# Sixteen registers per load in place of eight, on three engines, while a count matrix is built

## The chip, the cores and the metric

The kernel runs on one core of a Trainium2 chip. The metric is the device time of one execution in microseconds, the median of several runs on a chip.

## What is computed

The reference is four graph networks one after the other over the same 6250 nodes and 100000 edges, each on a normalized and clamped copy of the node rows `x` and added back to them. The third of them (`L2`) has three layers of this form:

```python
def _sage_layer(x, src, dst, Wl, Wr, bias, n_nodes):
    msg_sum = jax.ops.segment_sum(x[src], dst, num_segments=n_nodes)
    cnt = jax.ops.segment_sum(jnp.ones((src.shape[0], 1), x.dtype), dst, num_segments=n_nodes)
    mean = msg_sum / jnp.maximum(cnt, 1.0)
    return mean @ Wl + x @ Wr + bias
...
x = x + _L2_gnn_ref(h, edge_index, L2_gnn_W_agg, L2_gnn_W_root, L2_gnn_b)
```

The edges are sorted by `dst`. The other networks are a single such layer (`L0`), one with a product over each node's edges (`L1`) and three attention layers (`L3`).

## The kernel before

The program is written per engine, with semaphores between the engines. It runs eight passes over the edges (`k` 0 to 7). The edges lie in 784 tiles of 128; a pass takes them in 98 groups of 8 tiles. POOL gathers the source rows of a group from a table in DRAM (`RO<-table`, L967), PE multiplies each gathered tile by a one-hot matrix (L1455, `edge_pass`), and DVE adds the products into `acc` (L1934, `add_group`).

Pass 2 is the first layer of `L2`. Beside its groups it builds a matrix of counts, how many edges run from each node to each node, so that layers two and three (`k` 3 and 4) are dense products without gathers. The matrix is built by windows of 8 destination nodes, 784 of them. A step takes one tile of edges and one window; since the edges are sorted, 784 + 784 - 1 = 1567 steps cover every pair that meets. The steps start with group 9, some 17.6 to a group. A step is:

- DVE, `mask_step` (L2048, L2049): two comparisons make two masks of the tile, one over 128 source digits, one over 392 columns of the window. There are slots for eight steps (`RING`), so DVE waits until PE has done step `i` - 7. DVE writes out the order itself: up to six masks ahead of a group's additions (`LEAD`), the others between its eight additions.
- PE, `adjacency_step` (L1434, L1435): a matmul of 4 columns opens the bank of the next window, and one of 392 columns adds the tile's counts into the bank of the window. It waits for the masks (L1433) and for the eviction of the bank's last window. PE does all steps of a group after the group's own matmuls.
- ACT, `evacuations` (L1118): when the last step of a window is done, it copies the window's 392 columns to one of two slabs in `H`. After each 8 windows SP stores the slab to DRAM (`adjacency<-H`, L828, 1.6 MB, 98 of them), and ACT waits before it writes over a slab that is still being stored.

Which tile and which window a step has, and after which step a window is done, depends on the data. DVE works it out in the groups before (`plan_steps`, `plan_evacuations`) and leaves three rows of 16-bit integers in `G`: `tile_row`, `window_row` and `done_row`. The engines load these rows to registers, `LOAD_REGS` values at a time, where an index of a step or a window is a multiple of `LOAD_REGS`:

```python
if w % LOAD_REGS == 0:                                    # ACT, L1109
    s.load(done_regs, done_row[:, w:w + LOAD_REGS])
    steps_done = [s.snap(r, min_val=1, max_val=STEPS) for r in done_regs]
...
if i % LOAD_REGS == 0:                                    # PE, L1424
    pe.load(window_regs, window_row[:, i:i + LOAD_REGS])
    window_of[:] = [pe.snap(r, min_val=0, max_val=WINDOWS - 1) for r in window_regs]
...
if i % LOAD_REGS == 0:                                    # DVE, L2043
    v.load(tile_regs, tile_row[:, i:i + LOAD_REGS])
    tile_at[:] = [v.snap(r, min_val=0, max_val=ET - 1) for r in tile_regs]
```

Two other loads of registers read rows of 32-bit integers: DVE loads the 8 places of a group's additions (`seg0_row`, L1919), and ACT loads 4 places, or 1 for the last chunk, where it copies sums (`rank0_row`, L1066). The change does not touch them.

Of the kernel before, what the change touches and what calls it, by code (L numbers as in the profile page):

```python
# [73 lines left out]
SLABW = 64  # L74
SLABS = WINDOWS * WN // SLABW
SLAB_WORDS = NT * SLABW
LOAD_REGS = 8
BANKS = 4
FIRST_BANK = 3
PLAN_FROM = 2  # L80
# [12 lines left out]
def build(nc, a, out):  # L93
    ds = bass.ds
    with ExitStack() as ctx:
# [923 lines left out]
        def _(s):  # L1019
# [81 lines left out]

            done_regs = [s.alloc_register(f"done{j}") for j in range(LOAD_REGS)]

            def evacuations():
# [3 lines left out]
                for w in range(WINDOWS):  # L1108
                    if w % LOAD_REGS == 0:  # L1109
                        s.load(done_regs, done_row[:, w:w + LOAD_REGS])  # L1110
                        steps_done = [s.snap(r, min_val=1, max_val=STEPS) for r in done_regs]
                    if w % WN == 0 and w // WN >= 2:
                        s.wait_ge(slabs_moved, 16 * (w // WN))
                    s.wait_ge(stepped, steps_done[w % LOAD_REGS])
                    at = w % (2 * WN) // WN * SLAB_WORDS + w % WN * WN
# [147 lines left out]
        def _(pe):  # L1263
# [155 lines left out]

            window_regs = [pe.alloc_register(f"window{j}") for j in range(LOAD_REGS)]  # L1420
            window_of = []

            def adjacency_step(i):
                if i % LOAD_REGS == 0:  # L1424
                    pe.load(window_regs, window_row[:, i:i + LOAD_REGS])
                    window_of[:] = [pe.snap(r, min_val=0, max_val=WINDOWS - 1) for r in window_regs]
                now = window_of[i % LOAD_REGS]
                to = pe.snap(now % BANKS * 512 + FIRST_BANK * 512, min_val=FIRST_BANK * 512,
                             max_val=(FIRST_BANK + BANKS - 1) * 512)
                opened = pe.snap((now + 1) % BANKS * 512 + FIRST_BANK * 512 + MASKW,  # L1430
                                 min_val=FIRST_BANK * 512 + MASKW, max_val=(FIRST_BANK + BANKS - 1) * 512 + MASKW)
                pe.wait_ge(evacuated, pe.snap(now + AHEAD - 2, min_val=AHEAD - 2, max_val=WINDOWS + AHEAD))
                pe.wait_ge(masked, i + 1)  # L1433
                mm(PS[:, ds(opened, 4)], ones_bf[:], zeros_bf[:, 0:4], start=True, stop=True)  # L1434
                mm(PS[:, ds(to, MASKW)], lo_slot(i), mask_slot(i), start=False, stop=True,  # L1435
                   skip_group_check=True).then_inc(stepped, 1)
# [1072 lines left out]
```

## Time and profile before

| | us |
|---|---|
| median of 3 timed runs (8637.08 to 8640.74) | 8638.06 |
| the profiled execution | 8641.34 |
| its span, first to last instruction | 8639.6 |
| busy in the span: PE | 5378.8 |
| DVE | 5186.5 |
| POOL | 4858.9 |
| ACT | 1736.3 |
| the stage with the count matrix, 2386 to 3955 us of the span | 1569 |

The profile is of one execution. An engine is its datapath; the stream of instructions that feeds it (its sequencer, marked by a q behind the engine) has records of its own, and what only the stream does, such as loading registers, is not counted as busy. PEld is PE's loading of weights. "idle" is time of the datapath, put down to what ended it; "issue" there is time in which it waited for nothing that the profile shows but its own stream.

### The profile page before, as it was taken

The numbers are of one execution on the slowest core, as the hardware profiler recorded it, in microseconds if no ns is written. First come the engines' busy times: TensorE is split into PE (matmuls) and PEld (weight loads), VectorE is DVE, ScalarE is ACT, GpSimd is POOL, SyncE is SP. The second block draws the span as 40 slices with busy tenths as digits, with TensorE's granted clock in tenths as the row PEclk, the third lists the DMA queues.
The fourth block names the chain that finished last, engine by engine and source line by source line (L and its number), as shares of the span: only waits on it lengthen the run. The fifth ranks groups of instructions, "written<-read, shape, count | busy, mean of one in ns | idle before, by whom it ended". The sixth has DMA issues, their size and how long they took to land.

```text
span 8639.6 us, 109794 instructions
## 1 busy us (share of the span) xinstructions
PE 5378.8 (62%) x27420; PEld 3473.5 (40%) x27420; DVE 5186.5 (60%) x17135; ACT 1736.3 (20%) x2919; POOL 4858.9 (56%) x5045
## 2 busy tenths in 40 slices
PE   4655556666476676778999987254374552673532
PEld 3444433333333333334444444253342542443532
DVE  6786577777566666662000139685477862697845
ACT  6666644343222222221000000000000000100000
POOL 6777667776544444440000037777677777677774
PEclk8777777777666666668999985575655765656756
DMA  6555467776233333336878852332123321233321
GB/s 182 158 155 156 151 169 202 201 204 190 58 123 133 127 128 128 133 136 228 292 268 305 290 194 79 116 117 58 43 80 116 117 79 37 72 107 107 112 53 33
DMA packets 728941, 1217.37 MB, mean 141 GB/s; under 512 B 109340, under 2 KB 547085, under 8 KB 714832
## 3 DMA queue, kind: packets, MB, share of 16 engines
q1 hardware_dynamic: 552716, 847.76, 29.4%
q0 software_dynamic: 161120, 311.32, 13.9%
q10 hardware_dynamic: 14688, 53.48, 1.6%
q8 instruction: 170, 2.79, 0.1%
q14 instruction: 247, 2.02, 0.1%
HBM read 865.31 MB, written 346.85 MB: 140 GB/s over the span
## 4 chain that ended last, share of the span: by engine, by line
POOL 47%; PE 22%; issue 20%; DVE 7%; DVEq 1%; DMA 1%; ACT 1%; ACTq 0%; SPq 0%; POOLq 0%
POOL RO L997 26%; POOL RO L967 17%; PE PS L1498 12%; PE PS L1435 4%; PE PS L1455 3%; POOL nd L980 2%; POOL at_first L973 2%; PE PS L1434 1%; DVE acc L1934 1%; DVE cut_row L2049 1%; DVE bn L2048 1%; DVE shared L2049 1%; DVEq L2044 1%; POOL acc L1014 0%; PE PS L1345 0%
## 5 line engine op out<-in xcount | busy, mean ns | idle before, releaser
L997 POOL DMA_INDIRECT RO<-table,src_t x2346 | 2245.6, 957 | 2014.1 <-DMA table<-H 1255.6
L967 POOL DMA_INDIRECT RO<-table,src_t x2346 | 2270.8, 968 | 1555.5 <-issue 724.1
L1934 DVE TENSOR_TENSOR acc<-acc,PS 128x128 f32 x3910 | 1105.2, 283 | 1308.6 <-PE PS L1538 756.1
L1538 PE MATMUL PS<-RO 128*128 128x128 f32 x3060 | 683.1, 413 | 1175.1 <-DMA RO<-table,src_t 1154.5
L1538 PEld LDWEIGHTS PS<-RO 128*128 128x128 f32 x3060 | 631.3, 315 | 1220.4 <-DMA RO<-table,src_t 1199.9
L2149 DVE TENSOR_SCALAR RO<-PS,loc_t,shared 128x128 f32<-128x128 f32 x2346 | 950.6, 407 | 0.3
L1455 PE MATMUL PS<-RO 128*128 128x128 f32 x3128 | 637.7, 388 | 397.4 <-DMA RO<-table,src_t 382.4
L1455 PEld LDWEIGHTS PS<-RO 128*128 128x128 f32 x3128 | 608.4, 297 | 484.6 <-DMA RO<-table,src_t 461.3
L1118 ACT ACTIVATE H<-PS 128x392 f32<-128x392 f32 x784 | 385.5, 497 | 1211.9 <-PE PS L1435 1102.7
L2048 DVE TENSOR_SCALAR bn<-work,shared 128x128 bf16<-128x128 int16 x1567 | 426.1, 272 | 310.3 <-PE PS L1435 279.6
L1434 PE MATMUL PS<-work,ones_bf 3*128 3x4 bf16 x1567 | 278.1, 177 | 455.3 <-DVE cut_row L2049 194.6
L1434 PEld LDWEIGHTS PS<-work,ones_bf 3*128 3x128 bf16 x1567 | 149.2, 95 | 892.2 <-issue 886.4
L1611 PEld LDWEIGHTS PS<-als_bf,RO 128*128 128x128 bf16 x7056 | 308.2, 119 | 427.6 <-DVE RO L2331 269.8
L2343 DVE SCALAR_TENSOR_TENSOR H<-iota_row,srchi_t,PS 128x49 f32<-128x49 f32 x2352 | 468.6, 294 | 5.5 <-issue 5.4
L1611 PE MATMUL PS<-als_bf,RO 128*128 128x49 bf16 x7056 | 347.1, 219 | 164.4 <-DVE RO L2331 155.5
L1258 ACT ACTIVATE small<-small 128x49 f32<-128x49 f32 x3 | 0.7, 245 | 2020.6 <-DVE small L2395 2020.6
L1498 PE MATMUL PS<-GT,H 128*128 128x512 f32 (+1 forms) x966 | 394.1, 565 | 1.8 <-DMA GT<-adjacency 1.8
L1498 PE MATMUL PS<-GT,acc 128*128 128x512 f32 (+1 forms) x952 | 392.5, 569 | 0.1
L2331 DVE TENSOR_SCALAR RO<-PS,iota_col 128x1024 bf16<-128x1024 f32 x294 | 385.6, 1312 | 3.5 <-PE PS L1601 3.5
L1556 PE MATMUL PS<-ident,GT 128*128 128x128 f32 x784 | 180.9, 408 | 306.5 <-DVE GT L2180 211.1
L1435 PE MATMUL PS<-shared,bn 128*128 128x392 bf16 x784 | 347.2, 443 | 4.2 <-issue 0.2
L1435 PE MATMUL PS<-cut_row,bn 128*128 128x392 bf16 x783 | 334.4, 427 | 2.2 <-issue 0.2
(383 smaller groups left out, 8647.6 us busy)
## 6 DMA issues: line engine op xcount, KB each, us to landing
GT<-adjacency SPq DMA_DIRECT2D x126, 1792.0 KB, 7.2
adjacency<-H SPq DMA_DIRECT2D x98, 1568.0 KB
RO<-adjacency SPq DMA_DIRECT2D x42, 1792.0 KB, 7.2
RO<-table,src_t POOLq DMA_INDIRECT x4692, 3.1
staged<-RO ACTq DMA_DIRECT2D x102, 512.0 KB
H<-staged SPq DMA_DIRECT2D x102, 512.0 KB
soft_rows<-shared SPq DMA_DIRECT2D x196, 256.0 KB
H<-soft_rows SPq DMA_DIRECT2D x98, 512.0 KB, 3.9
```

The lines of the kernel that those rows point to most:

```text
L967: pool.indirect_dma_start(rows[:, h * HT + j, :], None, table[k % 2], at(src_t[:, t:t + 1]))\
L997: pool.indirect_dma_start(rows[:, g % 2 * HT + j, :], None, table[k % 2], at(src_t[:, t:t + 1]))\
L1434: mm(PS[:, ds(opened, 4)], ones_bf[:], zeros_bf[:, 0:4], start=True, stop=True)
L1435: mm(PS[:, ds(to, MASKW)], lo_slot(i), mask_slot(i), start=False, stop=True, skip_group_check=True).then_inc(stepped, 1)
L1455: last = mm(window_at(k, c, j), rows[:, r, :], onehot[:, r, :], start=True, stop=True)
L1498: last = mm(sums_at(c).rearrange("p (s d) -> p s d", d=SLABW), of[:, t, :], slot_of(n)[:, 0:nslabs(c), j, :], start=(t == 0), stop=(t == N ...
L1538: last = mm(PS[:, o:o + D], block[:, j * D:(j + 1) * D], onehot[:, h * HT + j, :], start=True, stop=True)
L1611: last = mm(PS[:, o:o + NT], hot_bf[:, h, j, :], als_bf[:, part * NT:(part + 1) * NT], start=(part == 0), stop=(part == 2))
L1934: tt(at, at, window_at(k, c, j), ALU.add).then_inc(added[h], 1 if j < n - 1 else HT - n + 1)
L2048: ts(lo_slot(i), iota_16[:, 0:D], slo_t[:, ds(t, 1)], None, ALU.is_equal)
L2149: return ts(onehot[:, c % 2 * HT + j, :], iota_ps, loc_t[:, t:t + 1], ex_t[:, t:t + 1], ALU.is_equal, ALU.mult)
L2343: last = stt(mask[:, j, :], iota_row[:, 0:NT], srchi_t[:, ds(e, 1)], cand[:, j, :], ALU.is_equal, ALU.mult, accum_out=als_t[:, ds(e, 1)])
```

## The change

One constant is changed, and with it the number of registers that each of the three engines sets aside and fills by one load.

```diff
-LOAD_REGS = 8
+LOAD_REGS = 16
```

1568 steps (one is spare) and 784 windows are both multiples of 16. DVE and PE issue 98 loads in place of 196, ACT 49 in place of 98.

```order
L1435 ISA
L1435 MATMUL PS<-cut_row,bn 128x392
L1425 TENSOR_LOAD GT
L1426 ISA
L1434 ISA
L1434 MATMUL PS<-work,ones_bf 128x4
```

and the same place now:

```order
L1435 ISA
L1435 MATMUL PS<-cut_row,bn 128x392
L1432 REGISTER_ALU
L1434 ISA
L1434 MATMUL PS<-work,ones_bf 128x4
```

The load and its register row are gone from this step, and the register instruction that every step without a load has stands in their place. At the steps that are multiples of 16 the load stays, with two register rows (`L1426 ISA x2`).

On DVE, before a mask with an index that is a multiple of 16, before:

```order
L2044 TENSOR_LOAD GT
L2045 ISA
L2048 ISA [waits stepped]
L2048 TENSOR_SCALAR bn<-work,shared 128x128
L2049 ISA
L2049 TENSOR_SCALAR shared<-work,GT,shared 128x392
```

and now:

```order
L2044 TENSOR_LOAD GT
L2045 ISA x2
L2048 ISA [waits stepped]
L2048 TENSOR_SCALAR bn<-work,shared 128x128
L2049 ISA
L2049 TENSOR_SCALAR shared<-work,GT,shared 128x392
```

One load with two register rows serves sixteen masks; at the odd multiples of eight both are gone. On ACT the load before every second slab (eight windows) is gone in the same way. POOL and SP have the same rows as before.

## Rows read from the trace of the kernel before

**Rows 1.** Stretches, the stage: us; busy PE, PEld, DVE, ACT, POOL; PE clock; DMA share, GB/s.
```profile
2386.00:3955.00 1569.00, 1105.50 (x4539) 597.17 (x4539) 992.40 (x3933) 386.10 (x788) 674.15 (x699) 0.64 0.36 130
```
**Rows 2.** Single lines, plan loads: shortest/median/longest ns, first and last start in us.
```profile
L1425 PEldq TENSOR_LOAD <-GT x196: 1916/1922/4991, 2386.4 to 3946.5; - x196
L2044 DVEq TENSOR_LOAD <-GT x196: 1822/1834/4812, 2386.4 to 3943.1; - x196
L1110 ACTq TENSOR_LOAD <-GT x98: 1732/2622/2832, 2386.5 to 3942.2; - x98
```
**Rows 3.** Single line: PE's register operations behind a load.
```profile
L1426 PEldq FUSED_REGOPS  x196: 140/173/183, 2388.6 to 3948.8; - x196
```
**Rows 4.** Timeline of PE in two places: start, length in us, instruction.
```profile
2716.62 0.51 PE L1435 MATMUL PS<-shared,bn 128*128 128x392 bf16 x1
...
2717.19 0.51 PE L1435 MATMUL PS<-cut_row,bn 128*128 128x392 bf16 x1
...
2725.21 0.34 PE L1435 MATMUL PS<-shared,bn 128*128 128x392 bf16 x1
...
2725.77 0.34 PE L1435 MATMUL PS<-shared,bn 128*128 128x392 bf16 x1
```
**Rows 5.** Waits in the stage: who, for whom, us in total, times, longest.
```profile
PE PS L1434 <- DVE cut_row L2049: 194.6, 61, 5.2
PE PS L1434 <- DVE shared L2049: 126.4, 67, 5.2
...
PE PS L1434 <- ACT H L1118: 12.8, 23, 1.5
```
**Rows 6.** A slab's issue (single line); stretches while it moves and after.
```profile
L828 SPq DMA_DIRECT2D adjacency<-H x1: 319/319/319, 2538.7 to 2538.7; - x1
...
2539.30:2543.20 3.90, 3.24 (x16) 2.74 (x14) 2.71 (x12) 0.50 (x1) 0.79 (x1) 0.62 0.98 412
2543.70:2546.00 2.30, 1.44 (x6) 0.57 (x6) 1.18 (x5) 0.44 (x1) 1.85 (x2) 0.93 0.20 57
```
**Rows 7.** PE's loads, single: first and last of A, B, C, others; last slab.
```profile
L1425 PEldq TENSOR_LOAD <-GT x1: 4473/4473/4473, 2539.4 to 2539.4; - x1
L1425 PEldq TENSOR_LOAD <-GT x1: 4410/4410/4410, 3864.9 to 3864.9; - x1
...
L1425 PEldq TENSOR_LOAD <-GT x1: 3397/3397/3397, 2400.4 to 2400.4; - x1
L1425 PEldq TENSOR_LOAD <-GT x1: 2360/2360/2360, 3881.3 to 3881.3; - x1
...
L1425 PEldq TENSOR_LOAD <-GT x1: 2107/2107/2107, 2386.4 to 2386.4; - x1
L1425 PEldq TENSOR_LOAD <-GT x1: 1922/1922/1922, 3939.6 to 3939.6; - x1
...
L1425 PEldq TENSOR_LOAD <-GT x1: 1930/1930/1930, 2393.7 to 2393.7; - x1
L1425 PEldq TENSOR_LOAD <-GT x1: 2273/2273/2273, 3946.5 to 3946.5; - x1
...
L828 SPq DMA_DIRECT2D adjacency<-H x1: 320/320/320, 3942.7 to 3942.7; - x1
```
**Rows 8.** DVE's slowed loads, first and last, and the slab before the first.
```profile
L828 SPq DMA_DIRECT2D adjacency<-H x1: 320/320/320, 2417.6 to 2417.6; - x1
...
L2044 DVEq TENSOR_LOAD <-GT x1: 2995/2995/2995, 2420.8 to 2420.8; - x1
L2044 DVEq TENSOR_LOAD <-GT x1: 4456/4456/4456, 3943.1 to 3943.1; - x1
```
**Rows 9.** Loads of 32-bit rows: eight values, mostly four, and one value.
```profile
L1919 DVEq TENSOR_LOAD <-seg_row x490: 593/598/1973, 61.4 to 8559.8; - x164
L1066 ACTq TENSOR_LOAD <-rank_row x65: 288/309/935, 1055.0 to 8585.7; - x65
L1066 ACTq TENSOR_LOAD <-rank_row x1: 293/293/293, 1102.0 to 1102.0; - x1
```

## The prediction

> **What bounds the kernel now.** I first read the busy times by stretch to find the stage that the change touches: 1569.0 us from 2386 to 3955, in which PE is busy 1105.50 us, DVE 992.40, POOL 674.15 and ACT 386.10 [rows 1]. No engine is full, so something outside the busy time holds the stage. Loads of registers are not counted as busy; the view of single source lines has them: 196 loads on PE with a median of 1.92 us and a longest of 4.99, 196 on DVE (1.83, longest 4.81) and 98 on ACT (2.62) [rows 2]. Each blocks its engine's instruction stream until the values are there; one row of fused register operations follows each on PE, 0.17 us [rows 3].
>
> Then the timeline of PE. Between loads the steps follow each other every 0.57 or 0.56 us (2716.62 to 2717.19, and 2725.21 to 2725.77), whether the large matmul of a step takes 0.51 us or 0.34 [rows 4]. The array is faster than its instruction stream there, so what PE has to issue sets the pace. Added up for the stage: 1567 steps x 0.566 = 887 us, the loads' 543 us (worked out below) and 196 x 0.17 = 33 for the register operations: 1463 of 1569 us. PE's stream is the bound, and its loads lie on the path almost whole. The waits say what fills the rest: PE's small matmul waits 194.6 + 126.4 us for masks of DVE, and 12.8 us in all for evictions of ACT [rows 5]. Much of the 321 us falls together with PE's own loads, since the view counts idle time of the array, whichever of the two held it.
>
> **What a load is made of.** The longest loads coincide with the stores of the finished slabs. The slab of 2538.7 moves at 412 GB/s, with 0.98 of the DMA time, from 2539.3 to 2543.2; afterwards it is 57 GB/s [rows 6]. PE's load that starts at 2539.4 takes 4.47 us, where the median of all is 1.92 [rows 2, 7]. I sorted PE's 98 loads before a step that is a multiple of 16 by their length and by when they start against the slab's issue [rows 7]:
> - A: 45 of 4.4 to 5.0 us, starting 0.3 us before the issue to 0.9 after (first 4.47, last 4.41); sum 212 us.
> - B: 24 of 2.3 to 4.3 us, starting 0.3 to 1.1 us before (first 3.40, last 2.36); sum 85 us.
> - C: 29 of 1.9 to 2.1 us, the first before any slab, the others 1.1 to 3.1 us before (first 2.11, last 1.92, for the slab issued at 3942.7); sum 56 us.
>
> The 98 loads before the odd multiples of eight (first 1.93, last 2.27) sum to 190 us. Together that is 543. On DVE it is the other half: its loads at odd multiples of eight sum to 268 us, 65 of them slowed (first 3.00 us, begun 3.2 us after the issue at 2417.6; last 4.46, begun 0.4 after that of 3942.7), its others to 182 [rows 8].
>
> A load that only touches the transfer is lengthened in part. So its eight values come one after the other through its whole time: 1.92 / 8 = 0.24 us each on PE, 0.23 on DVE, and some 0.8 us each while a slab moves (a load begun 3.2 us after the issue: 3.00 us, two values at 0.8 and six at 0.23). **I take the price per value, so sixteen cost 3.84 us on PE and 3.66 on DVE.** Against it stand the loads of 32-bit rows: four values 0.31 us, one value 0.29, and eight 0.60 on DVE [rows 9]. They look like a price per fetch of up to four words. But the eight 16-bit values of a plan row are no more than four words, and take six times 0.31 us; whatever joins the 32-bit ones does not join these. The bounds for sixteen are thus 1.92 us (a price of the instruction) and 3.84; I take the upper one, since only it explains partly lengthened loads. In the Trainium skill, "Runtime: NRT & Kernel Launch", section "Instruction fetch mechanics", a register load costs about 200 ns per register even in bulk; worked out from that figure, an estimate, PE's loads would be 196 x 1.6 or 98 x 3.2 us, 314 us either way, with nothing gained.
>
> **The change, part by part.**
> - PE: 98 loads of sixteen in place of 196 of eight, all of them at the steps that meet the slabs. Class A: the first eight values as now, the other eight come after the transfer at 0.24: as long as today's two loads, no change. Class B: the second eight start 1.4 to 3.7 us after the issue, inside the transfer; the DVE rows price a start there (4.46 us begun at 0.4, 3.00 begun at 3.2), and averaged over B's starts, most of them late in the transfer, I take 1.0 us over 1.92: 24 x 1.0 = 24. Class C: today both loads miss the transfer. Now the second eight start 1.9 us later, between 1.2 us before the issue and 0.8 after, where loads take C's 1.92 at one end, B's 2.36 and 3.40 and A's 4.41 to 4.47 at the other: about a third each 0.5, 2.0 and 2.8 us more, 1.8 in the mean: 28 x 1.8 = 50. Sum: **+74 us** on PE's stream, 543 to 617. Lower end 0 (no more hits than now), upper end +119: every load takes the full lengthening of about 2.9 us (98 x 2.9 = 284, against 165 in the rows now).
> - DVE: a load of sixteen starts about 2 us before the issue, so its second eight begin near the issue and cost about 3.0 us in the mean, against 2.74 now (268 / 98): 98 x 0.3 = 28 us more, 450 to 478. Its stream runs at most eight masks ahead of PE (8 x 0.566 = 4.5 us), and a load of 3.66 us with two register rows, or 5 to 6 when a slab catches it, uses that up where 1.83 did not. It starts before PE's load of the same step and ends before it, so part of it hides there. Behind it on DVE stand the masks and the eight additions of the group, and behind these the freeing of the gathered rows. I take **+25 us**, between 0 (all hidden) and +60.
> - ACT: 49 loads in place of 98, each once per two slabs. PE waits 12.8 us for evictions now, and ACT is busy for 386 us of the 1569. Taken as 0; what its cover costs if it is gone is the third rival.
> - The register operations stay (two rows per load of sixteen), and PE gets one more 0.1 us register instruction at the eight's odd multiples, for one load's dispatch less: 0.
> - SP, POOL and the DMA queues issue what they did. The slabs go out when their windows are done, later by what PE is later. Nothing outside the stage moves but in time.
>
> The sum: 74 + 25 = +99 us. The profiled execution took 8641.3 us in all (3.3 above the median of the timed runs), so it would take 8740, and the timed median **8737 us**.
>
> **The rivals.**
> - *The price is of the instruction, not of the value.* Then sixteen cost what eight do, and PE loses its 98 short loads (190 us), DVE about as much. For it speak the 32-bit rows (one value 0.29, four 0.31), against it the partly lengthened loads and the eight 16-bit values at 1.83. With 10 to 20 us of the gain left waiting elsewhere: 8638 - 170 = 8468 us. It decides from the point where sixteen values free of a slab cost under about 2.9 us (543 / 98 less 2.6 of lengthening); above it, the kernel is not faster. The Trainium skill, "DMA: Bandwidth & Descriptors", section "Latency and other measured facts", states a floor of about 600 ns per register load and unrolling to spread it, which would speak for this change; by the rows here a floor is nowhere above 0.29 us. Chance 0.09.
> - *Nothing changes.* Price per value, and the phase between loads and slabs shifts so that they meet no more than today, as class A shows it: 8638 us. If the loader split the sixteen in two loads the result would be the same, but the order shows one. Chance 0.09.
> - *ACT becomes the wait.* Its load of sixteen takes 3.5 to 5.2 us (twice 1.73, the shortest of eight, to twice 2.62, the median) [rows 2]; PE may run at most three windows ahead (its wait in L1432 and L1433), about six steps or 3.4 us. If PE's own load does not cover it, up to 49 x 2.6 = 127 us come on top; half of it gives 8800. PE's 12.8 us now speak against it. Chance 0.05.
> - The forecast, slower by the lengthened loads: 0.77.
>
> **How the numbers follow.** A measurement of this kernel tells about 0.2% (17 us) from no change. Faster comes from the first rival and a thin edge of the second: 0.10. Same is most of the second rival and the forecast's lower tail: 0.09. Slower is the forecast and the third rival: 0.81. The range must leave out at most 0.2; it gives up the first rival and most of the second, and runs from an eighth of the forecast's sum (8650) to PE's and DVE's upper ends together (8638 + 119 + 60 = 8815, rounded down). The forecast's own range is the same.
>
> **What would show it.** After: 98 loads on PE, the shortest 3.84 us, most at 6.0 to 6.8, sum near 617; 98 on DVE, the shortest 3.66; the stage near 1668 us, steps still 0.56 us apart between loads, all other stretches as long as before. A shortest load near 1.9 us proves the first rival; loads of 3.84 that miss the slabs the second; PE waiting for ACT's evictions by tens of us the third. If the loads come out as said and the stage does not lengthen, PE's stream was not the bound.

## The result and the profile after

The changed kernel takes **8750.69 us** (median of 6 runs, 8740.75 to 8760.31), the kernel before 8637.93 in the same series (6 runs, 8633.98 to 8643.11): a ratio of **1.0129, with a 95% interval of 1.0116 to 1.0142**, 113 us slower. The forecast was 8737 within 8650 to 8815. The profiled execution took 8739.05 us, 98 more than that of before (8641.34), and its span is 8737.3.

The stretch of the stage in the kernel after (columns as in [rows 1]):

```profile
2381.00:4055.00 1674.00, 1084.80 (x4539) 596.72 (x4539) 986.66 (x3932) 387.47 (x785) 664.58 (x699) 0.63 0.34 121
```

It is 1674 us in place of 1569 [rows 1], with the same 4539 matmuls and no engine more than 2 us busier than before. The first plan load of PE starts at 2381.1 where it started at 2386.4, and the span ends 98 us later: what was added was added here. The plan loads of the kernel after, one line each (columns as in [rows 2, 3]):

```profile
L1425 PEldq TENSOR_LOAD <-GT x98: 3783/6721/7016, 2381.1 to 4040.5; - x98
...
L2044 DVEq TENSOR_LOAD <-GT x98: 3585/4728/6822, 2381.1 to 4036.4; - x98
...
L1110 ACTq TENSOR_LOAD <-GT x49: 3408/6467/6576, 2381.1 to 4027.1; - x49
...
L1426 PEldq FUSED_REGOPS  x196: 110/168/188, 2385.1 to 4044.6; - x196
```

Half as many loads, each of about twice the length or more: the shortest went from 1.92 to 3.78 us on PE, from 1.82 to 3.59 on DVE and from 1.73 to 3.41 on ACT [rows 2]. PE's median of 6.72 us is not twice 1.92, since most loads now meet a slab's store: 79 of PE's 98 take 6 us or more, and only 10 under 3.9. The fused register rows are 196 as before. The waits of the stage after (columns as in [rows 5]):

```profile
PE PS L1434 <- DVE shared L2049: 292.7, 42, 7.4
...
PE PS L1434 <- DVE cut_row L2049: 143.7, 35, 7.3
...
PE PS L1434 <- ACT H L1118: 45.8, 12, 6.9
```

Read as they stand, the waits for DVE's masks grew from 321 to 436 us [rows 5] and explain the whole loss. They don't. This view counts idle time of PE's array, and while PE's stream stands in its own load the array is idle as well; the time is put down to whoever's semaphore came last. One place shows it. The slab of 2996.4 and the three loads around it, in the kernel after:

```profile
L2044 DVEq TENSOR_LOAD <-GT x1: 6639/6639/6639, 2995.1 to 2995.1; - x1
...
L1110 ACTq TENSOR_LOAD <-GT x1: 6543/6543/6543, 2995.8 to 2995.8; - x1
...
L828 SPq DMA_DIRECT2D adjacency<-H x1: 320/320/320, 2996.4 to 2996.4; - x1
...
L1425 PEldq TENSOR_LOAD <-GT x1: 6826/6826/6826, 2996.6 to 2996.6; - x1
```

and PE's timeline there (start, length, instruction, idle time before it and who ended it):

```profile
2996.38 0.17 PE L1434 MATMUL PS<-work,ones_bf 3*128 3x4 bf16 x1
2996.56 0.34 PE L1435 MATMUL PS<-cut_row,bn 128*128 128x392 bf16 x1
3004.19 0.18 PE L1434 MATMUL PS<-work,ones_bf 3*128 3x4 bf16 x1 [7.29 <-DVE shared L2049]
...
3004.81 0.18 PE L1434 MATMUL PS<-work,ones_bf 3*128 3x4 bf16 x1
...
3005.40 0.18 PE L1434 MATMUL PS<-work,ones_bf 3*128 3x4 bf16 x1
...
3005.97 0.18 PE L1434 MATMUL PS<-work,ones_bf 3*128 3x4 bf16 x1
```

The view says that PE waited 7.29 us for DVE; PE's own load held its stream from 2996.6 to 3003.4, which is 6.5 of them, and DVE's load was over at 3001.7. Behind it the steps follow each other every 0.57 to 0.62 us, as before [rows 4].

**A ledger of PE's stream** tells the two apart. I added up the records of PE's instruction stream from its first plan load to the end of the last step. "Loads" is the sum of its plan loads. "Masks" is the time that the stream stood over 0.15 us ahead of its wait in L1433, less the 0.06 us that it takes there anyway, and "evictions" the same ahead of L1434's register row, which carries the wait for ACT. (Some kernels below have an added line or two, which moves these lines down.) Each ratio is against executions of the kernel before in the same series; their medians were 8636.6 to 8650.8 us, so medians of two rows can differ by up to 0.16% for that alone.

| kernel (registers per load: PE, DVE, ACT) | timed median, us | ratio to before, 95% interval | PE's stream | loads | masks | evictions |
|---|---|---|---|---|---|---|
| before (8, 8, 8) | 8637.93 | 1 | 1566.8 | 542.7 | 28.5 | 29.9 |
| after (16, 16, 16) | 8750.69 | 1.0129 [1.0116, 1.0142] | 1672.7 | 606.6 | 30.1 | 63.9 |
| e1: 16, 8, 8 | 8775.25 | 1.0153 [1.0137, 1.0170] | 1696.6 | 620.8 | 55.4 | 46.1 |
| e2: 8, 16, 8 | 8693.20 | 1.0055 [1.0038, 1.0072] | 1615.7 | 535.9 | 71.9 | 40.1 |
| e3: 8, 8, 16 | 8694.84 | 1.0065 [1.0048, 1.0082] | 1615.9 | 543.5 | 25.7 | 79.9 |
| e4: 16 moved, 16, 16 | 8764.87 | 1.0137 [1.0120, 1.0153] | 1675.9 | 384.7 | 114.7 | 201.6 |
| e5: 16 moved, 8, 8 | 8561.74 | 0.9914 [0.9897, 0.9930] | 1485.7 | 375.5 | 52.6 | 85.6 |
| e10: 16 moved, 8, 16 | 8716.46 | 1.0092 [1.0075, 1.0108] | 1635.1 | 386.2 | 49.0 | 228.4 |
| e11: 16 moved, 8, 16 moved | 8540.65 | 0.9893 [0.9877, 0.9910] | 1474.5 | 396.5 | 59.1 | 46.4 |
| e12: 16 moved, 16, 16 moved | 8616.62 | 0.9979 [0.9970, 0.9989] | 1546.1 | 396.0 | 127.8 | 49.0 |
| e8: 4, 4, 4 | 8609.91 | 0.9966 [0.9955, 0.9978] | 1534.9 | 526.2 | 12.5 | 11.6 |
| e6: 8, 8, 8, rows of PE and DVE 32-bit | 8280.79 | 0.9581 [0.9565, 0.9597] | 1200.8 | 126.3 | 33.0 | 69.1 |
| e7: 16, 16, 8, rows of PE and DVE 32-bit | 8297.74 | 0.9605 [0.9589, 0.9621] | 1229.1 | 146.8 | 43.4 | 73.3 |
| e9: 8, 8, 8, all rows 32-bit | 8270.19 | 0.9575 [0.9559, 0.9591] | 1193.4 | 145.8 | 39.7 | 33.1 |

From before to after the stream is 106 us longer: 64 in its loads, 2 in waits for masks, 34 in waits for evictions, 6 in the rest.

### The profile page after: what moved, and what is told of

It reads as the page before. It is cut to its first block, busy times and chain, and to the rows that moved or that the text cites. A ratio compares the mean times of both kernels' runs of the same rounds, so it can differ in the third digit from the quotient of the medians.

```text
span 8737.3 us, 109647 instructions
## 1 busy us (share of the span) xinstructions
PE 5381.6 (62%) x27420; PEld 3495.4 (40%) x27420; DVE 5182.9 (59%) x17135; ACT 1738.1 (20%) x2919; POOL 4844.7 (55%) x5045
## 4 chain that ended last, share of the span: by engine, by line
POOL 46%; issue 22%; PE 22%; DVE 6%; DVEq 2%; ACTq 1%; DMA 1%; ACT 1%; SPq 0%; POOLq 0%
POOL RO L997 25%; POOL RO L967 17%; PE PS L1498 12%; PE PS L1435 4%; PE PS L1455 3%; POOL nd L980 2%; POOL at_first L973 2%; PE PS L1434 1%; ACTq L1110 1%; DVE acc L1934 1%; DVEq L2044 1%; DVE cut_row L2049 1%; DVE bn L2048 1%; DVE shared L2049 1%; POOL acc L1014 0%
## 5 line engine op out<-in xcount | busy, mean ns | idle before, releaser
L1434 PE MATMUL PS<-work,ones_bf 3*128 3x4 bf16 x1567 | 279.1, 178 | 584.0 <-DVE shared L2049 292.7
L1434 PEld LDWEIGHTS PS<-work,ones_bf 3*128 3x128 bf16 x1567 | 149.4, 95 | 1014.1 <-issue 1009.3
```

## The experiments

**The parts alone.** Each engine gets a constant of its own, and one of the three is set to sixteen.

```diff
-LOAD_REGS = 8
+PE_REGS, DVE_REGS, ACT_REGS = 16, 8, 8   # e1
+PE_REGS, DVE_REGS, ACT_REGS = 8, 16, 8   # e2
+PE_REGS, DVE_REGS, ACT_REGS = 8, 8, 16   # e3
```

*e1, PE alone.*

> PE alone loads sixteen, DVE and ACT eight. Theory (price per value, and PE's stream is on the path): PE's 98 loads sum to about 605 us as in the changed kernel, against 543, DVE's 196 to about 450; 8638 + 64 to 80 = 8700 to 8720 us. Rival (what costs is a load of DVE that lasts longer than the eight mask slots cover): PE alone costs little, under 8665 us.

Measured: 8775.25 us, not less than the 8750.69 of all three together (the intervals of the two ratios overlap; PE's stream is 24 us longer). PE's loads sum to 621 us, so the term of PE is there alone as well (+78). The rest I had not expected: the waits for masks doubled to 55 us, and 37 of these stand at steps 8 and 9 of each sixteen (the step's index modulo 16; 6 before). DVE still loads at the odd multiples of eight, where PE's stream no longer stops: the load of DVE had been hidden behind that stop. The waits for evictions rose by 16 us, with eight on ACT as before: 23 us of them stand at steps 8 to 13 of each sixteen, behind the place of PE's second load of before, where before there were 0.6.

*e2, DVE alone.*

> DVE alone loads sixteen. Theory: PE's 196 loads stay near 543 us, DVE's 98 sum to about 488; most of DVE's lateness hides in PE's own loads: 8638 + 20 to 40 = 8655 to 8680 us. Rival (the eight mask slots): above 8700 us, and PE's waits for masks rise from 321 us to about 430.

Measured: 8693.20 us, some 13 above the expected range. DVE's 98 loads got shorter in sum (417 us against 450), and yet the kernel is 0.55% slower: PE's waits for masks rose by 43 us, and 58 of the 72 stand at steps 0 and 1 of each sixteen, where DVE loads (5 before). Here the length of one stop counts, not the sum.

*e3, ACT alone.*

> ACT alone loads sixteen. Its 49 loads should sum to about 310 us (259 before). Theory: a stop of ACT of 6.4 us is longer than the three windows that PE may run ahead (3.4 us) and than PE's own load of eight in the same place (up to 4.9 us), so part of it shows as waits for evictions: 8638 + 15 to 50 us. Rival (ACT has time to spare, as the prediction took it): within 10 us of the kernel before, waits for evictions near 13 us.

Measured: 8694.84 us, 0.65% slower and just above the range. PE's waits for evictions rose from 30 to 80 us, 58 of them within 9 us behind the start of an ACT load. ACT's share is not 0.

The three parts alone sum to 2.73%; together they are 1.29%. The stops of three engines that fall together are paid for once.

**The place of the loads.** In e4 PE loads its sixteen at the odd multiples of eight, away from the slabs, and DVE and ACT load theirs as in the change; e5 has the same code with eight on DVE and ACT.

```diff
-if i % LOAD_REGS == 0:
-    pe.load(window_regs, window_row[:, i:i + LOAD_REGS])
+if i == 0 or i % PE_REGS == PE_REGS // 2:
+    n = PE_REGS // 2 if i == 0 or i + PE_REGS > STEPS + 1 else PE_REGS
+    pe.load(window_regs[0:n], window_row[:, i:i + n])
...
-now = window_of[i % LOAD_REGS]
+now = window_of[i if i < PE_REGS // 2 else (i - PE_REGS // 2) % PE_REGS]
...
+PE_REGS, DVE_REGS, ACT_REGS = 16, 16, 16   # e4
+PE_REGS, DVE_REGS, ACT_REGS = 16, 8, 8     # e5
```

> All three load sixteen, but PE at the odd multiples of eight (eight values ahead of step 0), where its loads missed the slabs before. Theory: PE's 97 long loads take 3.8 us each, their sum falls from 607 to about 375 us, and since PE's stream is the bound the time falls by 150 to 230 us from the changed kernel's 8751, to 8520 to 8600 us, below the kernel before. Rival (a stop of 3.8 us in one piece costs through the eight mask slots, wherever it lies): the sum falls as said, but the time stays at 8700 us or more.

Measured: 8764.87 us, no better than after. The loads did what they were moved for (median 3.79 us, their sum 222 us below that of after), and none of it came out: the waits for masks rose to 115 us and those for evictions to 202. The gain that I had expected fell with its assumption that PE's stream alone holds the stage.

> PE alone loads sixteen, at the odd multiples of eight; DVE and ACT load eight as in the kernel before. It differs from e1_pe16 (8775 us) in the place of PE's loads alone. Theory now (PE's stream is the path; its loads cost their time, and in e4 the stops of ACT and DVE of sixteen took the gain): PE's loads sum to about 385 us, its waits for evictions fall from e4's 202 us to some 30, the waits for masks stay under 120: 8490 to 8580 us. Rival (a stop of PE of 3.8 us costs wherever it lies, through the eight slots): above 8640 us with the sum at 385.

Measured: 8561.74 us, in the range, though the waits for evictions are 86 us where I had expected some 30. The same PE as in e4, and 203 us faster: DVE's or ACT's loads of sixteen had taken the gain. PE's sixteen, in one load away from the slabs, cost less than its eight of before (376 us against 543), and e1 and e5, which differ in nothing but the place of PE's loads, lie 214 us apart. e10 puts ACT alone back to sixteen:

```diff
-PE_REGS, DVE_REGS, ACT_REGS = 16, 8, 8     # e5
+PE_REGS, DVE_REGS, ACT_REGS = 16, 8, 16    # e10
```

> PE loads sixteen at the odd multiples of eight and ACT sixteen, DVE stays at eight: this differs from the run with PE alone at the odd multiples (8562 us) by ACT alone, and from the run with all three at sixteen (8765 us) by DVE alone. Theory (ACT's stop of sixteen took the gain, since PE's own stop no longer lies beside it): PE's loads sum to 375-395 us as there, PE's waits for evictions rise from 86 us to 150-220, the waits for masks stay at 50-60; 8620-8690 us. Rival (DVE's stop took it, and ACT's waits only follow): evictions stay under 110 us, masks at 50-60, 8550-8590 us.

Measured: 8716.46 us, above the theory's range and far above the rival's. ACT takes 155 of the 203 us, DVE the other 48 (by the ratios, 39). The waits for evictions are 228 us, of which 197 stand within 9 us behind the start of an ACT load. One place, first the ACT load and the PE load nearest to it:

```profile
L1110 ACTq TENSOR_LOAD <-GT x1: 6383/6383/6383, 2990.4 to 2990.4; - x1
...
L1426 PEldq TENSOR_LOAD <-GT x1: 3789/3789/3789, 2982.2 to 2982.2; - x1
```

then PE and ACT behind it, in the timeline of e10:

```profile
2993.16 0.18 PE L1435 MATMUL PS<-work,ones_bf 3*128 3x4 bf16 x1
...
2997.24 1.27 ACT L1118 ACTIVATE H<-PS 128x392 f32<-128x392 f32 x3 [6.35 <-DMA adjacency<-H]
...
2997.94 0.18 PE L1435 MATMUL PS<-work,ones_bf 3*128 3x4 bf16 x1 [4.15 <-ACT H L1118]
```

ACT's load begins at 2990.4 and holds ACT for 6.38 us; PE begins steps for another 2.8 us, until it is as many windows ahead as it may be, and then waits 4.15 us. ACT's idle time is put down to the slab's DMA, but by the kernel ACT waits at this window (L1113) for the slab before that one, which was stored by 2983.7 (SP's wait for it, L827, ended there); what held ACT was its own load. In the kernel after, 254 of ACT's 310 us of loads lie beside loads of PE; in e10 2 of 304 do. If this is the cause, ACT's load need only be moved to where PE's stands. e11 does that, four windows later:

```diff
-if w % ACT_REGS == 0:
-    s.load(done_regs, done_row[:, w:w + ACT_REGS])
+if w == 0 or w % ACT_REGS == 4:
+    n = 4 if w == 0 else min(ACT_REGS, WINDOWS - w)
+    s.load(done_regs[0:n], done_row[:, w:w + n])
...
-s.wait_ge(stepped, steps_done[w % ACT_REGS])
+s.wait_ge(stepped, steps_done[w if w < 4 else (w - 4) % ACT_REGS])
```

> As the run with PE at the odd multiples and ACT at sixteen (8716 us, waits for evictions 228 us, no part of ACT's 304 us of loads beside PE's), with ACT's load moved by four windows, to where PE's load lies. Theory (ACT's stop costs what of it lies outside PE's load beyond the windows that PE may run ahead): most of ACT's loads lie beside PE's and miss the slabs, about 3.4 us each, 49 of them 165-190 us; PE's waits for evictions fall from 228 to 30-90 us; 8520-8590 us. Rival (ACT's load of sixteen costs the same wherever it stands, its length alone counts): evictions stay over 150 us, 8660-8720 us.

Measured: 8540.65 us, 176 us faster than e10, with as many values per load on each engine. A load of ACT and the one of PE beside it, in e11:

```profile
L1111 ACTq TENSOR_LOAD <-GT x1: 3397/3397/3397, 2875.1 to 2875.1; - x1
...
L1427 PEldq TENSOR_LOAD <-GT x1: 3784/3784/3784, 2875.5 to 2875.5; - x1
```

and its row of the waits for ACT:

```profile
PE PS L1436 <- ACT H L1119: 7.4, 12, 1.0
```

ACT's loads are now short (182 us in all), 151 of these lie beside PE's, and of the waits for evictions 0.9 us is left within 9 us behind the start of an ACT load (46 in all). Both effects came with one edit, the shorter load and the cover; this run does not part them.

*e12, the same with DVE at sixteen*: the change's three sixteens, with the loads where they miss the slabs.

```diff
-PE_REGS, DVE_REGS, ACT_REGS = 16, 8, 16    # e11
+PE_REGS, DVE_REGS, ACT_REGS = 16, 16, 16   # e12
```

> The same with DVE at sixteen too, at the multiples of sixteen, where its loads miss the slabs: sixteen values on all three engines, as in the change, and no load begun where a slab moves. Theory (not the sixteen is slower, but where the loads of sixteen fall): PE's loads 375-395 us, DVE's 350-400, ACT's 165-190; DVE's longer stop costs some 50 us against the run beside this one, as it did with ACT's loads at their old place; 8560-8640 us, at or below before (8638). Rival (the stops of sixteen no longer hide one another and take it all back): 8700-8770 us.

Measured: 8616.62 us, 0.2% below before. So sixteen values per load need not be slower than eight: where the loads fall can turn the sign. It is not free of cost either, and no run has loads of eight moved away from the slabs to set beside this one. DVE's load of sixteen costs 76 us against e11 (I had said 50): the waits for masks go from 59 to 128 us, with fewer microseconds of loads (376 against 486).

**The price.** e8 sets the constant the other way.

```diff
-LOAD_REGS = 8
+LOAD_REGS = 4
```

> All three load four registers at a time. Price per value: PE's 392 loads take 0.95 us each where no slab moves, in sum 510 to 545 us, as with eight; each more load brings a register row and a dispatch (196 x 0.15 = 30 us on PE's stream), and the shorter stops save waits: between 8570 and 8660 us. Rival (a price per instruction): loads near 1.9 us, PE's stream 370 us longer, above 8900 us.

Measured: 8609.91 us, in the range. Four values cost PE 0.99 us (392 loads, the first line below) and ACT 0.89, about half of the shortest load of eight; DVE's median is 0.95: the price is by the value on all three engines. With shorter stops the waits fall from 58 us to 12.5 and 11.6, 34 us less, and that is the larger part of the gain; the loads give 16, and the rest of the stream, with twice as many register rows, takes 19 back.

```profile
L1425 PEldq TENSOR_LOAD <-GT x392: 982/988/3755, 2391.3 to 3923.2; - x196
...
L1110 ACTq TENSOR_LOAD <-GT x196: 878/886/906, 2391.4 to 3920.1; - x196
```

e6 goes back to eight and stores the rows of PE and DVE as 32-bit integers (PE's with an offset of two, so that the value waited for needs no addition).

```diff
-window_row, tile_row = (G[...].bitcast(U16) for i in range(2))
+window_row, tile_row = (G[...].bitcast(t)
+                        for i, t in enumerate((I32, I32)))
...
-step(copy(window_row[:, part], w[0:1, :]))
+step(ts(window_row[:, part], w[0:1, :], float(AHEAD - 2), None, ALU.add))
...
-pe.wait_ge(evacuated, pe.snap(now + AHEAD - 2, ...))
+pe.wait_ge(evacuated, pe.snap(now & 1023, ...))
```

> Eight registers as before, but PE's and DVE's rows hold 32-bit integers (the window's number plus two, so that the wait needs no addition). If the 32-bit rows' price holds (eight values 0.60 us, as for the places of the additions), PE's 196 loads fall from 543 to about 190 us and DVE's from 450 to about 200; PE's stream is then 887 + 190 + 33 = 1110 of 1569, and other work binds before that: 8638 - 250 to 350 = 8290 to 8390 us. Rival (the price belongs to the place or the row, not to the 16 bits): loads near 1.9 us as now, 8638 us.

Measured: 8280.79 us, 4.2% faster than before and a little better than expected. The loads in e6:

```profile
L1426 PEldq TENSOR_LOAD <-GT x196: 587/592/1779, 2388.6 to 3584.2; - x196
...
L2045 DVEq TENSOR_LOAD <-GT x196: 593/599/2080, 2388.6 to 3580.5; - x196
...
L1111 ACTq TENSOR_LOAD <-GT x98: 1737/2660/2826, 2388.7 to 3579.8; - x98
```

Eight 32-bit values take 0.59 us where eight 16-bit values take 1.92, at twice the bytes. PE's loads fall by 416 us, and the stream by 366; waits took back 44. e7 puts sixteen on top, and e9 gives ACT's row 32 bits too.

```diff
-LOAD_REGS = 8                              # e6
+PE_REGS, DVE_REGS, ACT_REGS = 16, 16, 8    # e7
```

> 32-bit rows as in e6_wide8, with sixteen registers on PE and DVE and eight on ACT. The 32-bit price is per fetch of four words: sixteen values 1.2 us where no slab moves, so PE's 98 loads sum to 118 us and more, as the 196 of eight do (126). The harm of sixteen should shrink with the price, to 8280 + 0 to 40 us. Rival (a price per instruction for 32-bit rows): 0.6 us per load of sixteen, sum about 65 us, up to 60 us faster than e6_wide8.

Measured: 8297.74 us, in the range; no gain over e6 (the intervals overlap), though 98 loads took the place of 196. The loads in e7:

```profile
L1426 PEldq TENSOR_LOAD <-GT x98: 1101/1107/3880, 2397.9 to 3616.0; - x98
...
L2045 DVEq TENSOR_LOAD <-GT x98: 1095/1099/1504, 2397.9 to 3611.7; - x98
```

Sixteen take 1.11 us, eight 0.59, four 0.31 [rows 9], so these rows have a price per four values (four and one were seen on ACT, eight and sixteen on PE and DVE), and sixteen bring nothing here either.

```diff
-done_row = G[...].bitcast(U16)             # e6
+done_row = G[...].bitcast(I32)             # e9
...
-s.wait_ge(stepped, steps_done[w % LOAD_REGS])
+s.wait_ge(stepped, s.snap(steps_done[w % LOAD_REGS] & 2047, ...))
```

> Eight registers a load and all three rows of 32 bits, ACT's too. Theory (the price goes by the fetch on ACT as on PE and DVE): ACT's 98 loads take about 0.6 us in place of 2.6 and sum to 60-80 us in place of 262; PE's waits for evictions fall from 69 us (rows of 32 bits on PE and DVE alone) to 20-60; 8220-8275 us. Rival (ACT's loads lie beside other work by now, and the waits for evictions come from its copies): the loads shrink as said, and the time stays within 10 us of 8281.

Measured: 8270.19 us. The loads of ACT shrank to 0.55 us, and the waits for evictions halved (69 to 33 us), but PE's loads took 20 us more than in e6. The intervals of e6 and e9 overlap: between theory and rival this is inconclusive. Either is more than 4% faster than before.

## Why it came out so, step by step

- **What bounds the stage.** PE's stream, as predicted, and its loads lie on it: the ledger's loads, masks and evictions account for 100 of the 106 us. But the stream is not the only bound. e4 took 222 us out of PE's loads and gained nothing, since ACT and DVE, no longer hidden behind them, became the wait. The prediction's step from "the loads lie on the path almost whole" thus holds only while the stops of DVE and ACT are short or covered: from e1 to e5 245 us less of PE's loads made PE's stream 211 us shorter, and in e6 416 us less made it 366 shorter.
- **The price per value** was right: 3.78 and 3.59 us at the least, where 3.84 and 3.66 were predicted. The first rival, a price of the instruction, is out; e8 shows the price by the value in the other direction, and the fetch of four values is a matter of the 32-bit rows (e6, e7).
- **PE's term: +74 predicted, +64 measured** (607 us against 617). The mechanism was as told: the loads hang on to the slabs, and their second halves run into the transfer. By the steps of its three classes the loads grew by 0 us (A, predicted 0), 30 (B, 24) and 33 (C, 50); only C's mean, taken by thirds, was too large. The loads of class B began 0.3 to 0.9 us before the issue, not up to 1.1, which the sum does not use.
- **DVE's term failed: +25 predicted, +2 measured.** The loads grew as told (489 us against 478; the prediction's own 3.0 against 2.74 us make 26 more, not 28), but the wait did not: of the waits for masks only 0.6 of 30 us end within 2 us behind the end of a DVE load (14 of 28 before), since 273 us of DVE's loads lie beside PE's (110 before); the others are spread over the steps. The cover that I had counted as partial is nearly whole as long as PE's stop falls at the same step and is as long; in e2 and e12, where it is not, the term is 43 us (against before) and 69 (against e11).
- **ACT's term failed: 0 predicted, +34 measured** in waits for evictions. This is the third rival in part. I took the 12.8 us of [rows 5] for slack, and they only showed that a stop of 2.6 us fits into the windows that PE may run ahead. A stop of 6.5 us does not, unless PE stops too. Of the 34 us, 11 stand within 9 us behind the start of an ACT load (20 against 9 before); the other 23 are not ACT's doing. They stand at steps 8 to 13 of each sixteen (23 us there against 0.6 before), where PE's second load of eight used to be. e1, with sixteen on PE alone, has them just so (23 us), e2 and e3, with eight on PE, do not (0.5 each). e11, whose PE loads stand at the odd multiples of eight, has 25 us at steps 0 to 5 instead. I read it so that PE's pause had given ACT time to catch up; the prediction had no term for losing it.
- **The sum** of 99 stands against 98 in the profiled executions and 113 in the timed medians. In PE's stream it is 106, mostly because the first plan load came 5 us sooner in the kernel after. That the sum came so close is in part luck: PE's term was too large by 10 and DVE's by 23, ACT's too small by 34, and 6 lie in the rest.
- **The second rival** (the phase shifts and nothing changes) is out as it was put, but its thought was the stronger one: e5 (sixteen on PE) and e12 (on all three), both faster than before, show that the place of the loads can turn the sign.

## What to carry to other kernels

Loading more registers at once saves only where a load has a price of its own; look for its price per value first, at two sizes in the trace, and for a layout that is fetched wider (rows of 32 bits brought 4%, the larger batch none). Where engines run a few steps ahead of each other, the length of a single stop against that lead counts, not the sum of the stops: halving the number of stops by doubling each can turn hidden ones into waits. Before one engine's stop is moved or shortened, see whose stops it covers: these must move along with it.

## What was not expected of the hardware

- A plan row of 16-bit values is loaded at 0.24 us a value on PE, whether by four (0.99 us), eight (1.92) or sixteen (3.79); 32-bit rows in the same place by four values at about 0.3 us (0.59 for eight, 1.11 for sixteen). The Trainium skill, "Runtime: NRT & Kernel Launch", section "Instruction fetch mechanics", states about 200 ns per register even in bulk, told there of loads from HBM; the rows here lie in SBUF. The 16-bit rows are near that; the 32-bit rows, at 0.07 us a register, are not, and for rows in SBUF the measurement decides.
- The Trainium skill, "DMA: Bandwidth & Descriptors", section "Latency and other measured facts", states a floor of about 600 ns for a register load. Four 32-bit values take 0.31 us here [rows 9], half of it.
- A 16-bit load that runs beside a slab's store takes up to 7.0 us for sixteen values on PE, against 3.78 free of it. On ACT all but the first of 49 loads took 5.99 us or more in the kernel after, and 3.4 in the median where they were moved away (e11).
